# Work moved between ScalarE and VectorE, spilled tiles requested at other places, and the products of the tail in another order, in a post-norm decoder layer with 4-bit weights

### Which function is being tuned?

```python
x = layernorm(x + attention(x, Wq, Wk, Wv, Wo))             # 16 heads of 64, rotary, causal
x = layernorm(x + matmul(fake_quant(x), fake_quant(ctx)))   # 1024 x 1024, 8 bits
Wg, Wu, Wd = (dequant4(codes, absmax).T for each)           # 1024 x 2752, 2752 x 1024: NF4[codes] * absmax
h = relu(x @ Wg + x @ g_lora_a @ g_lora_b) * (x @ Wu + x @ u_lora_a @ u_lora_b)
x = layernorm(x + h @ Wd + h @ d_lora_a @ d_lora_b)
```

### What does the change do?

Five things are done. ScalarE instead of VectorE scales the identity by the reciprocal row sums (`spread`), and VectorE takes the reciprocal ahead of the next head's masked maximum. VectorE instead of ScalarE does the Relu of the gate product and the copy of the turned activation. Tiles beside the projection go from 21 to 20 and spilled tiles from 14 to 13, which makes 33 tiles in the feed-forward stage. Six spilled tiles are requested between the last code loads, where they had come after all of them. In the output projection, the cross product and the last three down tiles, products are ordered by halves of 512 columns, and VectorE starts on the first half of the output projection when that half is complete.

```diff
-SPILL = 14
+SPILL = 13
-A_TILES = 21
+A_TILES = 20
...
-            def project(p):
+            def project(p, halves=(0, 1)):
...
-                for n in range(2):
+                for n in halves:
                     last = nc.tensor.matmul(acc[:, n], oT[:, p], wo[p % WO][:, n * BANK:(n + 1) * BANK],
                                             start=p == 0, stop=p == PAIRS - 1)
-                last.then_inc(o_done, 1)
+                if 1 in halves:
+                    last.then_inc(o_done, 1)
+                elif p == PAIRS - 1:
+                    last.then_inc(o_first_done, 1)
...
-            for p in range(PAIRS):
+            for p in range(PAIRS - WO):
                 project(p)
+            for n in range(2):
+                for p in range(PAIRS - WO, PAIRS):
+                    project(p, halves=(n,))
...
-            for kt in range(KT):
-                pe.wait_ge(q_copied, kt // (KT // 2) + 1)
-                for n in range(2):
+            for n in range(2):
+                for kt in range(KT):
+                    if n == 0 and kt % (KT // 2) == 0:
+                        pe.wait_ge(q_copied, kt // (KT // 2) + 1)
                     last = nc.tensor.matmul(acc[:, n], q1T[:, kt], ctx_q[:, kt, n * BANK:(n + 1) * BANK],
                                             start=kt == 0, stop=kt == KT - 1)
-                    if kt == KT - 1:
-                        last.then_inc(acc_done, 1)
+                last.then_inc(acc_done, 1)
...
                     deq.term(act, stage)
+                h = i - 1
+                if 0 <= h < HEADS:
+                    act.wait_ge(inv_done, h + 1)
+                    wait(act, turned_done, h - SPREADS + 1)
+                    nc.scalar.activation(spread[:, h % SPREADS], ident[:], ACT.Copy, scale=row_sum[:, h:h + 1]
+                                         ).then_inc(spread_done, 1)
...
+                h = i - 1
+                if 0 <= h < HEADS:
+                    dve.wait_ge(exp_done, h + 1)
+                    nc.vector.reciprocal(row_sum[:, h:h + 1], row_sum[:, h:h + 1]).then_inc(inv_done, 1)
                 if i < HEADS:
                     dve.wait_ge(score_done, i + 1)
...
-                h = i - 1
-                if 0 <= h < HEADS:
-                    dve.wait_ge(exp_done, h + 1)
-                    nc.vector.reciprocal(row_sum[:, h:h + 1], row_sum[:, h:h + 1]).then_inc(inv_done, 1)
-                    wait(dve, turned_done, h - SPREADS + 1)
-                    dve.wait_ge(inv_done, h + 1)
-                    nc.vector.tensor_scalar(spread[:, h % SPREADS], ident[:], row_sum[:, h:h + 1], None, ALU.mult
-                                            ).then_inc(spread_done, 1)
...
-            dve.wait_ge(o_done, PAIRS)
             for n in range(2):
+                dve.wait_ge(*((o_done, PAIRS) if n else (o_first_done, 1)))
...
+            between = {SPILL + first_down: range(LATE, LATE + 3), SPILL + first_down + 2: range(LATE + 3, min(LATE + 6, SPILL))}
+
             def load_late(i):
...
-            for i in range(LATE, SPILL):
+                for i in between.get(p, ()):
+                    load_late(i)
+            for i in range(LATE + sum(len(fs) for fs in between.values()), SPILL):
                 load_late(i)
...
-            down(by[14:])
+            down(by[14:19])
             pe.wait_ge(td_copied, 1)
             pe.wait_ge(db_landed, 16 * P // RP)
             for i in range(2):
+                down(by[19:], halves=(i,))
                 nc.tensor.matmul(y_ps[i], tdT[:], db[:, i * BANK:(i + 1) * BANK], start=False, stop=True
                                  ).then_inc(y_done, 1)
...
-                nc.scalar.activation(h[:, c % 2, 0:CHUNKS[c]], gu_bank(c, 0), ACT.Relu
-                                     ).then_inc(relu_done, 1)
...
-                nc.scalar.activation(hT[:, f:f + k], h_turned[:, 0:k], ACT.Copy, scale=UNIT).then_inc(h_copied, 1)
...
+                nc.vector.tensor_scalar(h[:, c % 2, 0:CHUNKS[c]], gu_bank(c, 0), 0.0, None, ALU.max
+                                        ).then_inc(relu_done, 1)
...
+                nc.vector.tensor_scalar(hT[:, f:f + k], h_turned[:, 0:k], UNIT, None, ALU.mult).then_inc(h_copied, 1)
...
                 deq.step(dve, stage)
+                for c in at(gate_ready, stage):
+                    relu(c)
                 for c in at(ready, stage):
                     hidden(c)
+                for c in at(turned, stage):
+                    copy_h(c)
```

More of the change, by code:

```diff
@@ L593, in attention_phase @@
         o_done = sem("o_done")
+        o_first_done = sem("o_first_done")
         x_added = sem("x_added")
@@ L1112, in _ @@
         def _(act):
-            def relu(c):
-                act.wait_ge(gu_done, 1 if c == 0 else c + 2)
-                wait(act, h_turned_done, c - 1)
-                nc.scalar.activation(h[:, c % 2, 0:CHUNKS[c]], gu_bank(c, 0), ACT.Relu
-                                     ).then_inc(relu_done, 1)
-            def copy_h(c):
-                act.wait_ge(h_turned_done, c + 1)
-                f, k = c * BANK // P, CHUNKS[c] // P
-                nc.scalar.activation(hT[:, f:f + k], h_turned[:, 0:k], ACT.Copy, scale=UNIT).then_inc(h_copied, 1)
             for stage in range(first, first + 7):
@@ L1130, in _ @@
                 deq.term(act, stage)
[L1131 to L1134, removed]
             act.wait_ge(td_done, 1)
@@ L1140, in _, with relu, copy_h @@
         def _(dve):
+            def relu(c):
+                dve.wait_ge(gu_done, 1 if c == 0 else c + 2)
+                wait(dve, h_turned_done, c - 1)
+                nc.vector.tensor_scalar(h[:, c % 2, 0:CHUNKS[c]], gu_bank(c, 0), 0.0, None, ALU.max
+                                        ).then_inc(relu_done, 1)
+            def copy_h(c):
+                dve.wait_ge(h_turned_done, c + 1)
+                f, k = c * BANK // P, CHUNKS[c] // P
+                nc.vector.tensor_scalar(hT[:, f:f + k], h_turned[:, 0:k], UNIT, None, ALU.mult).then_inc(h_copied, 1)
             def hidden(c):
```

### What does the profiler show before the change?

How to read it: one execution, slowest core, us unless ns; L and a number is a source line. 1 busy time by engine, 2 the same in 40 slices (tenths; PEclk the granted TensorE clock), 3 DMA queues, 4 the chain that set the end, 5 groups by cost and what they waited for, 6 DMA issues and landing times. The chain is left out here.

```text
span 421.8 us, 4427 instructions; the slowest of 8 cores (412.5 to 421.8 us)
## 1 busy us (share of the span) xinstructions
PE 339.3 (80%) x1270; PEld 194.8 (46%) x1270; DVE 300.1 (71%) x385; ACT 312.8 (74%) x341; POOL 261.1 (62%) x152
## 2 busy tenths in 40 slices
PE   3999999799999468666678249999799985827992
PEld 1446545788888236444433114444344433403441
DVE  0266959995666288999985789978769768587304
ACT  1554757876999565876898467999999999999200
POOL 2133673766888255655367255998887989789500
PEclk9999999989999858896989786999899999976998
DMA  7999995799996499631279116775863505569001
GB/s 201 292 328 297 311 312 165 184 291 329 338 345 210 92 326 335 219 99 51 46 237 338 79 56 183 213 249 178 284 214 99 163 7 183 187 240 332 12 0 50
DMA packets 27160, 85.13 MB, mean 202 GB/s; under 512 B 4032, under 2 KB 5440, under 8 KB 27072
## 3 DMA queue, kind: packets, MB, share of 16 engines
q1 hardware_dynamic: 27136, 84.85, 63.7%
HBM read 74.35 MB, written 7.86 MB: 195 GB/s over the span
## 5 line engine op out<-in xcount | busy, mean ns | idle before, releaser
L271 POOL TENSOR_TENSOR ring<-ring,scale_rows 128x1024 f32<-128x1024 f32 x66 | 172.2, 2609 | 93.8 <-DVE ring L251 92.7
L251 DVE TENSOR_TENSOR ring<-term_b,sum 128x1024 f32<-128x1024 f32 x66 | 80.7, 1222 | 37.2 <-ACT term_b L192 35.1
L192 ACT ACTIVATE bent<-code,slope_bias 128x1024 f32<-128x1024 int32 x66 | 75.4, 1142 | 29.6 <-DMA code<-in_codes 29.5
L242 DVE SCALAR_TENSOR_TENSOR sum<-term_a,sum 128x1024 f32<-128x1024 f32 x66 | 80.4, 1218 | 16.1 <-ACT term_a L192 15.0
L259 POOL TENSOR_SCALAR sum<-code 128x1024 f32<-128x1024 int32 x66 | 74.0, 1122 | 18.6 <-DMA code<-in_codes 13.3
L192 ACT ACTIVATE term_a<-bent,slope_bias 128x1024 f32<-128x1024 f32 x66 | 73.0, 1106 | 10.4 <-DVE sum L242 10.4
L192 ACT ACTIVATE bent<-bent,slope_bias 128x1024 f32<-128x1024 f32 x66 | 75.2, 1139 | 0.0
L1032 PE MATMUL gu<-ring,x2T 128*128 128x512 f32 (+1 forms) x160 | 66.9, 572 | 8.3 <-POOL ring L271 7.4
L192 ACT ACTIVATE term_b<-clamp_a,slope_bias 128x1024 f32<-128x1024 f32 x66 | 72.9, 1105 | 0.5 <-DVE ring L251 0.4
L228 DVE TENSOR_SCALAR clamp_a<-code 128x1024 f32<-128x1024 int32 x66 | 58.5, 886 | 20.8 <-DMA code<-in_codes 20.8
L431 PE MATMUL qkv_acc<-x_all,w_qkv_slots 128*128 128x512 f32 x128 | 58.1, 615 | 7.5 <-DMA x_all<-in_xT 6.9
(11 more groups left out here) (121 smaller groups left out, 332.5 us busy)
## 6 DMA issues: line engine op xcount, KB each, us to landing
code<-in_codes SPq DMA_DIRECT2D x66, 512.0 KB, 6.3
w_qkv_slots<-in_w_qkv SPq DMA_DIRECT2D x24, 512.0 KB, 10.4
spill<-ring SPq DMA_DIRECT2D x14, 512.0 KB, 10.0
late<-spill SPq DMA_DIRECT2D x14, 512.0 KB, 7.4
ctx_raw<-in_ctx SPq DMA_DIRECT2D x8, 512.0 KB, 5.6
wo_slots<-in_w_o SPq DMA_DIRECT2D x6, 512.0 KB, 9.2
scale_rows<-in_scales SPq DMA_DIRECT2D x5, 512.0 KB, 4.6
scale_rows<-in_scales SPq DMA_DIRECT2D x10, 256.0 KB, 6.9
```

The costliest lines, as they stand in the source:

```text
L192: self.nc.scalar.activation(out, src, ACT.Prelu, bias=self.bias[:, j:j + 1], scale=scale, alpha=alpha).then_inc(done, 1)
L242: self.nc.vector.scalar_tensor_tensor(out=total, in0=self.term_a[:], scalar=OFFSET, in1=total, op0=ALU.add, op1=ALU.add).then_inc(self.a_a ...
L251: self.nc.vector.tensor_tensor(self.ring[:, slot_of(p)], self.term_b[:], total, ALU.add).then_inc(self.b_added, 1)
L271: self.nc.gpsimd.tensor_tensor(slot, slot, rows, ALU.mult).then_inc(self.weight_ready, 1)
```

### What were the times without the change?

| what | value |
|---|---|
| profiled execution, its own time | 423.58 us |
| span of its slowest core | 421.8 us (cores: 412.5 to 421.8) |
| TensorE matmul busy | 339.3 us (80%) |
| VectorE busy | 300.1 us (71%) |
| ScalarE busy | 312.8 us (74%) |
| GpSimd busy | 261.1 us (62%) |
| ScalarE busy in 265 to 395 us | 126.2 of 130 us |
| VectorE busy in 165 to 205 us (heads) | 38.7 of 40 us |
| ScalarE busy in 165 to 205 us (heads) | 29.1 of 40 us |
| DMA share in 0 to 115 us (projection) | 0.92, 276 GB/s |

### Faster or slower?

The kernel now needs 1.1% less time.

The changed kernel takes 421.67 us (median of 5 runs), the kernel before 426.11 us (median of 5): a ratio of 0.9892, with a 95% interval from 0.9854 to 0.993. That is 1.1% or some 4.6 us, where 17 were forecast. Some runs of every kernel show a lower granted clock on one or both groups of four cores and take longer: the medians count them, the ratios and intervals do not.

The account below looks back on a forecast made before the run. With the spilled tiles' landing off TensorE's path, ScalarE's dequantizing chain was taken to bind the end. Gains of 12.5 + 5 + 2 + 1.5 = 21, less about 4, gave 17 us: 410 us, range 402 to 419.

Parts of the forecast that it names:

- the tail: End of the kernel: early requests take the spilled tiles' landing off TensorE's path; products end at about 402 instead of 414.4, 12 us.
- the head start: Stages before the tail: the dequantizing chain shifts earlier, by 5 us from heads, 2 from projections, 1.5 from halves.
- one of VectorE's last additions: End of the kernel: moving this addition under the last products is worth half a microsecond more.
- 5.2 us of products after the last scaled tile: Tail: one first half (0.86), a low-rank product (0.86), three second halves (2.6) and a low-rank product (0.86) follow.
- The output projection by halves: Output projection: ordering by halves gains, together with the cross product, 1 to 2 us, entered as 1.5.
- The last three down tiles by halves: Tail: three second halves, 2.6 us, stand after the last ring tile, within the 5.2 us of products.
- The cross product by halves: Cross product: ordering by halves gains, together with the output projection, 1 to 2 us, entered as 1.5.
- The heads: Attention heads: others wait for VectorE; moving its 11.8 us of spreads to ScalarE, at some 4 us there, gains 5 us.
- The feed-forward stage: Copies and Relus leaving ScalarE save at most 6.5 us, one more tile costs four passes; 2 us net, eaten by stalls.
- The tile and the store fewer beside the projection: Projections of queries, keys and values: one tile and one store fewer beside them give about 2 us.
- The 4 us for contention and a lower clock: Deduction of about 4 us for spilled loads delaying code loads and a lower TensorE clock from denser work.

### Why was the prediction wrong: the tail came out as forecast, the head start did not?

**The main cause.** The kernel became 1.1% faster (0.9892, 0.9854 to 0.993) because six spilled down-projection tiles are now requested between the last code loads, and TensorE no longer waits for them after the last codes. With those requests alone put back behind the codes it takes 431.20 us, 1.0169 of the kernel before. Of the 11.5 us that they save in the tail, more than half is given back ahead of it: by the output projection in halves, and by a longer dequantizing in the feed-forward stage.

**The tail: right.** Forecast were 12 us less between the last dequantized tile and the end of the products, and half a microsecond for one of VectorE's last additions under them. In the median over the cores, the stretch from the last ring addition to the second addition of the output fell from 21.1 to 9.6 us, 11.5 less. The addition gave nothing: from the end of the products to the end of the span it is 7.4 us before and after on the slowest core, since the first addition ran under the last product before, too.

The forecast had 5.2 us of products after the last scaled tile. On four of the eight cores it was 5.5 us, and on the other four 6.3 to 7.9. On the slowest core the scaling ended at 406.1 us and the products at 412.4, 6.3 later. TensorE had stood idle for 3.7 us until 402.53, because the copy of the low-rank product, which it waits for ahead of the last three tiles, stands behind ScalarE's last pass. Behind this idling the granted clock was 0.52, about the lower of its two levels, 1.2 GHz, and it was 1.00 in the stretches ahead of the idling and behind:

```profile
386.70:398.70 12.00, 12.00 (x69) 5.52 (x67) 8.88 (x9) 12.00 (x13) 10.87 (x7) 1.00 0.08 31
402.50:408.00 5.50, 5.47 (x7) 2.04 (x8) 1.14 (x1) 0.00 (x0) 3.34 (x2) 0.52 0.00 0
408.00:412.00 4.00, 4.00 (x11) 1.63 (x9) 0.69 (x1) 0.00 (x0) 0.00 (x0) 1.00 0.00 0
```

(Busy time of each engine by stretch; the third number from the end is the granted clock.) A product of 512 columns is two passes of TensorE. The six passes of the three first halves took 5.55 us there, where the six of the second halves took 2.58. But only the last two of them stand behind the last scaling: 1.7 us instead of the 0.86 forecast.

**The head start of the dequantizing chain: wrong, and the step that failed.** The forecast put 8.5 us on top of the tail: 5 from the heads, 2 from the projections of queries, keys and values, 1.5 from the halves of the output projection and of the cross product, and nothing net from the feed-forward stage. On the slowest core the last ring addition came at 402.4 us instead of 393.2, 9.2 later; in the median over the cores 4.7 later.

- *The output projection by halves, forecast as a gain: the wrong sign.* From the last copy of turned probabilities to the first norm it took 29.7 us instead of 24.1. The last weight tile lands at 230 to 231 us on the slowest core whatever the order; by halves, one first half and five second halves stand behind the last landing, where by pairs the second halves fill the waits. What the forecast counted did come: the first norm's square root starts 1.9 us after the last product instead of 3.3, since VectorE starts on the first half early. What it put at nothing was 5.1 us: the last product ends 7.2 us after the last landing instead of 2.1 (medians over the cores). Some of that is clock: TensorE now idles 2.29 and 1.62 us before the last two landings, and behind them the granted clock is 0.60, so that four passes start some 0.85 us apart in place of 0.43. With whole pairs again, that stage takes 25.4 us and the kernel 0.9766 (0.9695 to 0.9837, from two runs) of the kernel before.
- *The last three down tiles by halves, within the forecast's own 5.2 us.* The same thing stands there and went unseen. By halves, three second halves follow the last scaled tile; in whole pairs only one would, as the two tiles before it are scaled earlier. By 0.43 us per pass that is four passes or 1.7 us, an estimate; the early addition that it buys gave nothing. No run tried it.
- *The cross product by halves:* 14.8 us between the two norms before and after, so no gain.
- *The heads, 5 us forecast:* 66.4 to 63.5 us, 2.9 less. With the scaling of the identity on VectorE again they take 65.7 us, but from the first exponential to the first norm it is then 93.6 us against 93.4: that gain does not reach the norm, since the output projection's last weight tile lands 84.3 us after the first exponential against 84.1. Whether it moved the kernel's time is not shown. Much of the 735 ns of one such scaling was waiting beside GpSimd, and the waiting moved on: 12.8 us left VectorE and its roundings and clamps grew by 7.7. On ScalarE one took 399 ns, 6.4 us in all against the 4 forecast. The Trainium skill (SBUF — State Buffer, section "SBUF: two separate sides") calls the port pair that VectorE and GpSimd share an exclusive lock, held for the whole instruction; the rounding of 2.73 us beside a scaling of 2.90 us agrees.
- *The feed-forward stage, forecast as even:* the second norm to the last ring addition grew from 142.7 to 146.4 us. The moved tile costs 2.8 us of it (143.6 with it put back), the Relus and copies on VectorE gain 3.4 (149.8 with them on ScalarE again), and ScalarE's waits grew from 0.5 to 2.95 us for codes and from 3.1 to 6.3 us for sums.
- *The tile and the store fewer beside the projection, 2 us forecast:* the last copy of the values starts at 137.3 us before and 136.6 after, and at 136.4 with the tile and the store put back. So they gave nothing that can be told from the spread. The DMA share in the first 115 us was 0.92 and is 0.93. But the tile has a use that the prediction missed: it goes with the fourteenth spilled tile. With it put back, the dequantizing is 2.8 us shorter and the tail 4.1 us longer, since that spilled tile is requested after the last codes, and the kernel takes 0.9899 of the kernel before, the same as the change.

**The 4 us for contention and a lower clock** were right in kind for the contention: spilled loads among the codes do delay them. With only these requests and the new order of the last down tiles in the kernel before, the waits for codes rise from 0.5 to 3.95 us and the kernel takes 418.75 us, 0.986. But with the requests behind the codes again in the changed kernel, these waits fall only from 2.95 to 2.2 us. So not all of the later codes comes from them; how it divides between them, the scale rows that the queue waits for, and ScalarE's faster pace stays open. A lower clock by denser work did not come: from 265 to 395 us TensorE was busy 119.6 us instead of 108.7 on the slowest core, and the granted clock was 0.97 instead of 0.93.

### What carries over to other kernels?

Before products are regrouped so that a consumer starts early, look at what the producer waits for last: if it is the landing of its last operand, everything that the new order puts behind that landing is added to the path. An edit that takes a wait out of the end of the path is worth the whole wait only if nothing before it gets longer; here 11.5 us left the tail, and the time kept 4.6. An edit that shortens a stage whose successor waits for a load may gain nothing, so measure on past that load. Where one ordered queue feeds a bound engine, count what is put ahead of each load as well as what is moved forward. Compare each stage's length over all cores, since single cores of one execution differ by 9 to 14 us.

### What did the runs show of the hardware?

After 3.7 us without work, TensorE's first six passes of 512 columns took 5.55 us at a granted clock of 0.52, and six directly behind them 2.58 us at 1.00. An identity scaled by one value per row, 128x128, took VectorE 735 ns in the mean on one core and up to 906 ns on another, and ScalarE 399 ns. VectorE's single ones ranged from 0.29 to 1.74 us on the first of these cores, and the five longest ended 0.08 us after a scaling of GpSimd that had begun before them.
